# Four graph layers on one core: rows of x in three buffers updated in place, another order of the first loads and of the parts

## The chip, the core and the metric

The kernel runs on one core of one Trainium2 chip. TensorE does the matrix products and the transposes, into the eight banks of the accumulation memory; VectorE (DVE), ScalarE (ACT) and GpSimd (POOL) do the work on elements; SyncE (SP) issues the transfers. The metric is device time in microseconds (us), lower is better.

## What is computed

Sixteen graphs of 512 nodes, with rows x (512 x 256) and a weight matrix adj (512 x 512) each, go through four layers. Each layer is `x = x + layer(relu(layernorm(x)), adj)`:

```python
# layer 0, three hops
e = leaky_relu(sj[:, None, :] + si[:, :, None] + ab, 0.2);  t = A * exp(e);  t = t / sum(t)
for k in range(3):
    H = H + Xk @ Wk[k] + bk[k];  Xk = t @ Xk
# layer 1
A = exp(leaky(8 * tanh((s_i + s_j) / 8), 0.1)) * adj;  out = (A / sum(A) * sum(adj)) @ x @ w
# layer 2, eight heads of 32
attn = softmax(q @ k.T * scale * (adj + adj));  out = (attn @ v) @ Wo + bo
# layer 3
out = relu(concat([x, adj @ x / deg]) @ W.T)
```

All data is float32. Large products are made of three products of rounded parts (high by high, high by low, low by high).

## The kernel before

The rows of a graph lie as four blocks of 128 nodes. Every piece of work is a part with a name, a number and a graph, and one list, built from the text `ORDER`, gives the order in which each engine runs its own parts. An entry such as `turn:27:2` is part 27 of `turn`, and the last number says by how many steps its graph lags behind: in step t it belongs to graph t - 2. `build_sequence` runs the whole text once a step, for t from 0 to 18, and leaves out the parts whose graph does not exist. So in one step the third layer of one graph, the softmax of the same graph and the first two layers of the next one are interleaved. Each engine follows the list strictly and waits on semaphores (`done[name]`) where a part needs another.

The parts that matter here, in the order of the data. Layer 0: `stats0`, `var0` (VectorE), `rstd0` (GpSimd), `norm0` (VectorE), `turn_h0` (TensorE, L440), `high0` (ScalarE, L575) and `low0` (VectorE, L792) give the turned rows in two rounded parts; `g_c` and `g_ab` multiply them with `wg` (L381); `si` and `si_copy` make a row of s; `e_pre`, `e_exp`, `alpha0`, `a_high0`, `a_low0` make the weights; `hop1` and `hop2` apply them. Layer 1: the same start, then `y` (L381), `y_copy` (ScalarE, L615 and L616: a column and 256 columns), `s1` and `s1_copy` (L428, L620), and for each of four blocks `t_tanh` (L625), `t_pre` (a leaky step, L629), `t_exp` (L632), `alpha1` (VectorE), `a_high1` (ScalarE, L605), `a_low1` (VectorE); `agg1` applies the weights (L413 to L420). Layer 2: `qk` and `v`, and then 32 tiles, each of which goes through `score` (TensorE, four tiles at a time, L499), `mask` (VectorE, product with adj and row maximum, L895), `negate` (GpSimd), `exp` (ScalarE, L659), `inverse` (VectorE, L900), `scale` (GpSimd, L729), `turn` (TensorE, four transposes, L506) and `p_copy` (ScalarE, L671); eight tiles are a `weight` (TensorE, L517) with its `ctx` (ScalarE, L679), and `out2` (L528), `x_out2` end the layer. Layer 3: `turn_h3`, `z` (L381, with `w3t`), `z_copy`, `adj3` (L401), `mix3`, `x3`, and `store`. `turn_adj` (L460) and `adj_copy` turn adj of the next graph.

The rows of x are loaded into `x_raw`, which layers 0 and 1 update; `x2` writes the sum of layer 1 into `x[g % 2]`, from which the store reads. `load_x` waits for the last `x2` of the graph before; the first `x2` waits for the store of two graphs before. At the start SyncE issues adj, x and then the weights one by one; VectorE waits for all of the first twelve (`s_raw`) before `weights0` (L927 to L949), which makes `wg` and what else layer 0 needs, and `g_c` waits for its end.

```python
ONCE = {("norm0", 3): [("weights0", 0)], ("g_bias", 3): [("weights1", 0)]}
```

Of the kernel before, what the change touches and what calls it, by code (L numbers as in the profile page):

```python
# [30 lines left out]
UNIT = 8  # L31

# [3 lines left out]
    stats0:0:1 turn_adj:2:1 high2:1:2 low2:1:2 mix3:2:3 adj_copy:0:1 x3:0:3 var0:0:1 adj_copy:1:1 rstd0:0:1  # L36
    stats0:1:1 var0:1:1 qk:0:2 stats0:2:1 stats0:3:1 x3:1:3 var0:2:1 rstd0:1:1 var0:3:1 deg:0:1 qk:1:2
    adj_copy:2:1 x3:2:3 rstd0:2:1 qk:2:2 q_out:0:2 mix3:3:3 norm0:0:1 norm0:1:1 norm0:2:1 q_low:0:2 turn_adj:3:1
    k_out:0:2 rstd0:3:1 k_low:0:2 norm0:3:1 turn_h0:0:1 score:0:2 turn_h0:1:1 turn_h0:2:1 q_out:1:2 deg:1:1
    q_low:1:2 mask:0:2 adj_copy:3:1 mask:1:2 x_bias:0:2 turn_h0:3:1 high0:0:1 negate:0:2 v:0:2 negate:1:2  # L40
    high0:1:1 low0:0:1 low0:1:1 exp:0:2 mask:2:2 v:1:2 negate:2:2 mask:3:2 inverse:0:2 v_out:0:2 score:1:2
    exp:1:2 negate:3:2 scale:0:2 v_out:1:2 g_c:0:1 exp:2:2 mask:4:2 qk:3:2 inverse:1:2 exp:3:2 negate:4:2
    mask:5:2 negate:5:2 exp:4:2 inverse:2:2 exp:5:2 turn:0:2 k_out:1:2 mask:6:2 g_c:1:1 g_bias:0:1 p_copy:0:2
    mask:7:2 inverse:3:2 scale:1:2 negate:6:2 scale:2:2 turn:1:2 inverse:4:2 score:2:2 k_low:1:2 scale:3:2
    turn:2:2 g_bias:1:1 mask:8:2 mask:9:2 g_c:2:1 negate:7:2 g_c:3:1 g_bias:2:1 g_bias:3:1 p_copy:1:2 exp:6:2
    turn:3:2 scale:4:2 inverse:5:2 negate:8:2 p_copy:2:2 mask:10:2 mask:11:2 exp:7:2 negate:9:2 exp:8:2
    scale:5:2 si:0:1 turn:4:2 inverse:6:2 scale:6:2 deg:2:1 exp:9:2 p_copy:3:2 inverse:7:2 score:3:2 scale:7:2
    mask:12:2 si_copy:0:1 p_copy:4:2 e_pre:0:1 g_ab:0:1 turn:5:2 e_pre:1:1 e_exp:0:1 turn:6:2 alpha0:0:1
    e_exp:1:1 inverse:8:2 g_copy:0:1 e_pre:2:1 alpha0:1:1 g_ab:1:1 a_high0:0:1 p_copy:5:2 e_pre:3:1 inverse:9:2
    negate:10:2 g_low:0:1 g_ab:2:1 mask:13:2 turn:7:2 a_low0:0:1 p_copy:6:2 e_exp:2:1 scale:8:2 g_copy:1:1  # L50
    mask:14:2 e_exp:3:1 mask:15:2 alpha0:2:1 g_copy:2:1 g_ab:3:1 negate:11:2 a_high0:1:1 negate:12:2 p_copy:7:2
    a_high0:2:1 negate:13:2 turn:8:2 negate:14:2 g_low:1:1 x_bias:1:2 alpha0:3:1 g_low:2:1 score:4:2 negate:15:2
    a_high0:3:1 g_copy:3:1 a_low0:1:1 scale:9:2 exp:10:2 a_low0:2:1 a_low0:3:1 g_low:3:1 inverse:10:2 exp:11:2
    p_copy:8:2 exp:12:2 scale:10:2 turn:9:2 inverse:11:2 mask:16:2 weight:0:2 mask:17:2 scale:11:2 p_copy:9:2
    exp:13:2 negate:16:2 negate:17:2 inverse:12:2 hop1:0:1 turn:10:2 hop1:1:1 mask:18:2 inverse:13:2 exp:14:2
# [948 lines left out]
```

## Time and profile before

| | before |
|---|---|
| time, median of 3 runs | 1632.78 us (1632.65 to 1634.37) |
| profiled run | 1633.13 us, span 1631.3 us |
| TensorE products busy | 1507.4 us (92%) |
| VectorE busy | 1263.0 us (77%) |
| ScalarE busy | 1189.2 us (73%) |
| GpSimd busy | 727.8 us (45%) |
| TensorE's mean granted clock | 0.967 |
| transfers | 39.71 MB, mean 24 GB/s |

The span runs from the first to the last instruction. Busy time is the time in which an engine executes anything; TensorE's instructions overlap, and their ends are modelled. The granted clock is a share of full speed, 2.4 GHz; its other level is 1.2 GHz. "Idle before" is what an engine waited ahead of an instruction, with the instruction that released it.

### The profile page before, as it was taken

To read this page: it belongs to the slowest core of one execution; us is meant where nothing else is said; L and a number is where in the kernel's file an instruction comes from. 1 tells how busy PE (TensorE), PEld (TensorE's weight loads), DVE (VectorE), ACT (ScalarE), POOL (GpSimd) and SP (SyncE) were. 2 spreads that over 40 slices of the span, in tenths; PEclk is the share of its full clock that TensorE was granted. 3 is DMA by queue.
4 is the path that set the end of the run, shared out by engine and by line. 5 is a ranking of instruction groups with operands and counts; after the bars stand their busy time and mean duration, and the time that the engine had idled before them with its cause. 6 is when DMAs were issued, how large, how long until landed. Compare 5 with 4: busy or idle time off the path is not lost.

```text
span 1631.3 us, 34788 instructions
## 1 busy us (share of the span) xinstructions
PE 1507.4 (92%) x11932; PEld 1259.6 (77%) x11932; DVE 1263.0 (77%) x3973; ACT 1189.2 (73%) x2765; POOL 727.8 (45%) x1607
## 2 busy tenths in 40 slices
...
DMA packets 30205, 39.71 MB, mean 24 GB/s; under 512 B 2000, under 2 KB 21456, under 8 KB 30032
## 3 DMA queue, kind: packets, MB, share of 16 engines
...
## 4 chain that ended last, share of the span: by engine, by line
PE 83%; ACT 8%; DVE 5%; issue 2%; DMA 1%; SPq 0%; POOL 0%; POOLq 0%; ACTq 0%; DVEq 0%
PE bank L381 26%; PE bank L506 13%; PE bank L517 7%; PE bank L401 7%; PE bank L499 6%; PE bank L413 6%; PE bank L420 6%; PE bank L419 6%; PE bank L528 3%; PE bank L440 3%; ACT alpha L625 2%; PE bank L460 2%; ACT scores L659 1%; DVE alpha L813 1%; DVE scores L895 1%
## 5 line engine op out<-in xcount | busy, mean ns | idle before, releaser
L729 POOL TENSOR_SCALAR scores<-scores,inverse 128x512 f32<-128x512 f32 x512 | 368.6, 726 | 150.6 <-DVE inverse L900 150.5
L895 DVE CUSTOM_DVE_ANT_0 scores<-bank,adj 128x512 f32<-128x512 f32 x512 | 339.0, 684 | 59.6 <-PE bank L499 36.4
L659 ACT ACTIVATE scores<-scores,minus_peak 128x512 f32<-128x512 f32 x512 | 376.2, 752 | 3.7 <-POOL minus_peak L724 1.7
L671 ACT COPY probs_t<-bank 128x512 f32<-128x512 f32 x512 | 285.8, 614 | 33.1 <-PE bank L506 33.1
L506 PE MATMUL bank<-ident,scores 128*128 128x128 f32 x2048 | 286.5, 275 | 6.7 <-POOL scores L729 3.5
L710 POOL TENSOR_SCALAR var_eps<-mean_var 128x1 f32<-128x1 f32 x256 | 62.2, 243 | 504.9 <-DVE mean_var L772 501.1
L506 PEld LDWEIGHTS bank<-ident,scores 128*128 128x128 f32 x2048 | 230.9, 140 | 56.9 <-issue 22.5
L575 ACT ACTIVATE ht<-bank 128x512 fp32r<-128x512 f32 x128 | 69.2, 592 | 190.8 <-PE bank L440 190.8
L724 POOL TENSOR_SCALAR minus_peak<-peak 128x1 f32<-128x1 f32 x512 | 113.3, 225 | 205.0 <-DVE peak L895 202.3
L381 PE MATMUL bank<-wg,ht 128*128 128x258 f32 (+1 forms) x768 | 163.0, 356 | 12.1 <-DVE dmax L949 11.6
L714 POOL TENSOR_TENSOR rstd<-var_eps,minus_half 128x1 f32<-128x1 f32 x256 | 152.6, 596 | 21.3
L381 PEld LDWEIGHTS bank<-wg,ht 128*128 128x128 f32 x768 | 121.0, 195 | 37.1 <-DVE dmax L949 11.9
L381 PE MATMUL bank<-w3t,ht 128*128 128x512 f32 x384 | 123.6, 493 | 24.5 <-ACT ht L575 24.5
L381 PEld LDWEIGHTS bank<-w3t,ht 128*128 128x128 f32 x384 | 94.4, 251 | 50.5 <-issue 27.8
L419 PE MATMUL bank<-value_low,alpha_high 128*128 128x256 f32 x512 | 129.9, 285 | 0.0
L420 PE MATMUL bank<-value_high,alpha_low 128*128 128x258 f32 x512 | 129.6, 285 | 0.0
L499 PE MATMUL bank<-k,q 32*128 32x512 f32 x1536 | 124.4, 424 | 5.1 <-DVE peak L895 4.7
L792 DVE SCALAR_TENSOR_TENSOR ht<-bank,ht 128x512 fp32r<-128x512 f32 x128 | 83.6, 685 | 55.2 <-ACT ht L575 54.9
L517 PE MATMUL bank<-probs_t,v 128*32 128x256 f32 x2048 | 123.8, 382 | 1.0 <-ACT probs_t L671 0.9
L401 PE MATMUL bank<-z,adj_t 128*128 128x256 f32 x512 | 115.6, 379 | 0.0
L659 ACT ACTIVATION_READ_ACCUMULATOR scores<-scores,minus_peak 128x1 f32 x512 | 113.4, 221 | 0.0
L900 DVE RECIPROCAL inverse<-sums 128x1 f32<-128x1 f32 x512 | 76.7, 156 | 40.5 <-ACT scores L659 39.3
...
## 6 DMA issues: line engine op xcount, KB each, us to landing
...
```

What stands on the lines that cost most here:

```text
L381: last = pe.matmul(to, left(a, c), right(b, c), start=(n == 0 and c == 0), stop=(n == 2 and c == DC - 1))
L401: last = pe.matmul(to, weights[:, j, i * P:(i + 1) * P], values[:, j, :], start=(j == 0), stop=(j == NT - 1))
L419: pe.matmul(to[:, 0:D], alpha_high[:, j, i * P:(i + 1) * P], low[:, j, 0:D], start=False, stop=False)
L420: last = pe.matmul(to[:, 0:width], alpha_low[:, j, i * P:(i + 1) * P], high[:, j, :], start=False, stop=(j == NT - 1))
L499: last = pe.matmul(to[head][:, :], q[a][mine, c, r * P:(r + 1) * P], k[b][mine, c, :], start=(n == 0), stop=(n == 2))
L506: last = pe.transpose(to[:, c * P:(c + 1) * P], scores[:, i % RING, c * P:(c + 1) * P], ident[:, :])
L517: last = pe.matmul(to[head * HD:(head + 1) * HD, 0:2 * P], v[:, c, lo:lo + HD], probs_t[:, i % 2, head, c, :], start=(c == 0), stop=(c == ...
L659: act.activation(scores[:, s, :], scores[:, s, :], ACT.Exp, bias=minus_peak[:, s:s + 1], accum_out=sums[:, s:s + 1]).then_inc(done["exp"], 1)
L671: act.copy(probs_t[:, unit % 2, head, :, half * P:(half + 1) * P], bank[b][:, :].rearrange("p (c n) -> p c n", n=P)).then_inc(done["p_copy ...
L714: pool.tensor_tensor(rstd[layer][:, i:i + 1], var_eps[:, layer, i:i + 1], minus_half[:, :], ALU.pow)\
L729: pool.tensor_scalar(scores[:, s, :], scores[:, s, :], inverse[:, s:s + 1], 0.0, ALU.mult, ALU.add)\
L895: dve.tensor_tensor_reduce(scores[:, s, :], bank[b][:, :], adj[par][:, r, :], MASK_SCALE, LOWEST, ALU.mult, ALU.max, peak[:, s:s + 1]).the ...
```

## The change

Three row buffers `x[g % 3]` take the place of `x_raw` and `x[g % 2]`; all layers update the rows in place. `x2` waits for no store any more; `load_x` waits for the store of three graphs before instead of `x2`. SyncE's first issues are x of graph 0, the layer 0 weights in three groups with a semaphore each, adj, and then the rest. The first rounding of the layer 0 weights (`wg[0]`, six copies) moves from VectorE to ScalarE, `weights0` is shorter, and a new part `bias0` after `low0:1` makes the constants that `g_bias` needs. The columns of `wg` hold the hops in the places that `K0_AT` names. `ORDER` is a new text with the same 528 parts; most of layer 0, the first part of layer 1 and of the softmax have a lag that is one smaller, so the step now begins in the middle of `y`. `FIRST` lists 47 parts of graph 0 that run ahead of step 0; `LAST` is empty. The instructions of all parts but `weights0` stay as they are.

```diff
@@ module level @@
+X_BUFFERS = 3
 ORDER = """
...
-    turn:30:2 turn:31:2 turn_h1:0:1 turn_h1:1:1 p_copy:28:2 norm1:2:1 norm1:3:1 p_copy:29:2 turn_h1:2:1
-    p_copy:30:2 turn_h1:3:1 p_copy:31:2 x_out2:0:2 high1:0:1 high1:1:1 low1:0:1 low1:1:1 weight:3:2 y:0:1
-    stats3:0:2 y:1:1 ctx:3:2 y_copy:0:1 var3:0:2 stats3:1:2 var3:1:2 dinv:0:2 y_copy:1:1 y:2:1 y_low:0:1
-    y_copy:2:1 y:3:1 out2:1:2 y_copy:3:1 rstd3:0:2 y_low:1:1 s1:0:1 y_low:2:1 s1_copy:0:1 x3:3:3 t_tanh:0:1
-    t_tanh:1:1 rstd3:1:2 norm3:0:2 norm3:1:2 x_out2:1:2 stats3:2:2 turn_h3:0:2 var3:2:2 turn_h3:1:2 t_tanh:2:1
-    stats3:3:2 var3:3:2 rstd3:2:2 norm3:2:2 rstd3:3:2 norm3:3:2 turn_h3:2:2 t_pre:0:1 t_pre:1:1 turn_h3:3:2
-    t_exp:0:1 high3:0:2 low3:0:2 high3:1:2 low3:1:2 alpha1:0:1 t_exp:1:1 t_tanh:3:1 t_pre:2:1 a_high1:0:1
-    t_pre:3:1 z:0:2 t_exp:2:1 alpha1:1:1 y_low:3:1 z:1:2 store:0:3 a_low1:0:1 t_exp:3:1 alpha1:2:1 a_high1:1:1
-    a_high1:2:1 alpha1:3:1 a_low1:1:1 a_high1:3:1 a_low1:2:1 z:2:2 a_low1:3:1 z:3:2 z_copy:0:2 agg1:0:1 inv2:0:1
...
-    turn_h2:3:1 high2:0:1 low2:0:1 adj3:2:2 adj3:3:2 turn_adj:0:0 turn_adj:1:0
+    load_adj:0:0 inverse:29:2 exp:30:2 negate:31:2 y:1:1 y:2:1 y_copy:0:1 y_copy:1:1 y:3:1 turn:27:2 y_low:0:1
+    exp:31:2 y_copy:2:1 inverse:30:2 y_copy:3:1 inverse:31:2 scale:29:2 turn:28:2 s1:0:1 y_low:1:1 turn:29:2
+    p_copy:27:2 out2:0:2 p_copy:28:2 store:0:3 s1_copy:0:1 load_x:0:0 p_copy:29:2 scale:30:2 x_out2:0:2
+    t_tanh:0:1 y_low:2:1 t_tanh:1:1 stats3:0:2 t_tanh:2:1 t_pre:0:1 turn:30:2 scale:31:2 p_copy:30:2 t_pre:1:1
+    stats3:1:2 turn:31:2 p_copy:31:2 t_exp:0:1 y_low:3:1 weight:3:2 var3:0:2 rstd3:0:2 t_exp:1:1 alpha1:0:1
+    t_pre:2:1 t_tanh:3:1 norm3:0:2 t_exp:2:1 t_pre:3:1 var3:1:2 stats0:0:0 var0:0:0 alpha1:1:1 stats0:1:0
+    a_high1:0:1 alpha1:2:1 a_low1:0:1 t_exp:3:1 ctx:3:2 a_high1:1:1 out2:1:2 alpha1:3:1 turn_h3:0:2 a_high1:2:1
+    a_low1:1:1 a_low1:2:1 rstd0:0:0 a_high1:3:1 a_low1:3:1 rstd3:1:2 x_out2:1:2 stats3:2:2 var3:2:2 agg1:0:1
+    stats3:3:2 rstd3:2:2 norm3:1:2 var3:3:2 inv2:0:1 scale2:0:1 agg1:1:1 var0:1:0 rstd3:3:2 turn_h3:1:2
+    norm3:2:2 x2:0:1 norm3:3:2 stats0:2:0 turn_h3:2:2 turn_h3:3:2 stats2:0:1 agg1:2:1 inv2:1:1 high3:0:2
...
+    var0:3:0 norm0:0:0 adj3:1:2 norm0:1:0 adj3:2:2 mix3:0:2 adj3:3:2 turn_adj:0:0 high2:0:1 low2:0:1 high2:1:1
+    rstd0:2:0 low2:1:1 x3:0:2 adj_copy:0:0 rstd0:3:0 qk:0:1 norm0:2:0 qk:1:1 turn_h0:0:0 norm0:3:0 turn_h0:1:0
...
+    scale:23:1 negate:26:1 norm1:0:0 inverse:24:1 turn:22:1 p_copy:20:1 weight:1:1 turn:23:1 norm1:1:0 rstd1:3:0
+    norm1:2:0 exp:25:1 p_copy:21:1 exp:26:1 p_copy:22:1 ctx:1:1 negate:27:1 turn_h1:0:0 norm1:3:0 p_copy:23:1
+    turn_h1:1:0 turn_h1:2:0 turn_h1:3:0 inverse:25:1 high1:0:0 score:7:1 scale:24:1 inverse:26:1 high1:1:0
+    scale:25:1 exp:27:1 mask:28:1 mask:29:1 low1:0:0 low1:1:0 negate:28:1 inverse:27:1 scale:26:1 turn:24:1
+    p_copy:24:1 negate:29:1 exp:28:1 mask:30:1 weight:2:1 turn:25:1 turn:26:1 deg:3:0 inverse:28:1 scale:27:1
+    exp:29:1 ctx:2:1 p_copy:25:1 negate:30:1 scale:28:1 y:0:0 mask:31:1 p_copy:26:1
+"""
+FIRST = """
+    load_adj:0:0 load_x:0:0 stats0:0:0 var0:0:0 stats0:1:0 rstd0:0:0 var0:1:0 stats0:2:0 var0:2:0 rstd0:1:0
+    stats0:3:0 var0:3:0 norm0:0:0 norm0:1:0 rstd0:2:0 rstd0:3:0 norm0:2:0 turn_h0:0:0 norm0:3:0 turn_h0:1:0
+    turn_h0:2:0 turn_h0:3:0 high0:0:0 high0:1:0 low0:0:0 low0:1:0 g_c:0:0 g_c:1:0 g_bias:0:0 g_bias:1:0 g_c:2:0
+    g_c:3:0 g_bias:2:0 g_ab:0:0 g_bias:3:0 turn_adj:0:0 adj_copy:0:0 deg:0:0 turn_adj:1:0 adj_copy:1:0 deg:1:0
+    turn_adj:2:0 adj_copy:2:0 deg:2:0 turn_adj:3:0 adj_copy:3:0 deg:3:0
+"""
+K0_AT = (2 * D, 0, D)
...
-ONCE = {("norm0", 3): [("weights0", 0)], ("g_bias", 3): [("weights1", 0)]}
+ONCE = {("norm0", 3): [("weights0", 0)], ("low0", 1): [("bias0", 0)], ("g_bias", 3): [("weights1", 0)]}
...
 def build_sequence():
-    tokens = [(name, int(i), int(lag)) for name, i, lag in (word.split(":") for word in ORDER.split())]
-    steps = B + max(lag for _, _, lag in tokens)
+    first, period, last = parts_of(FIRST), parts_of(ORDER), parts_of(LAST)
+    placed = set(first + last)
+    middle = [(name, i, t - lag) for t in range(B + max(lag for _, _, lag in period)) for name, i, lag in period]
+    middle = [part for part in middle if 0 <= part[2] < B and part not in placed]
     sequence = []
...
+    for name, i, g in first + middle + last:
+        sequence.append((name, i, g))
+        if g == 0:
+            sequence += [(n, k, 0) for n, k in ONCE.get((name, i), [])]
     return sequence
@@ gnn_program @@
-        x = [sb(f"x{i}", [P, NT, D]) for i in range(2)]
-        x_raw = sb("x_raw", [P, NT, D])
+        x = [sb(f"x{i}", [P, NT, D]) for i in range(X_BUFFERS)]
...
+            with nc.allow_non_contiguous_dma(reason="small vectors, once"):
+                sp.dma_start(x[0][:, :, :], x_v[0]).then_inc(s_x_in[0], 16)
+                sp.dma_start(raw_k0.rearrange("p k c n -> p (k c) n"), Wk0.rearrange("k (c p) n -> p (k c) n", p=P))\
+                    .then_inc(s_raw_k, 16)
+                sp.dma_start(raw_v0, Wv0.rearrange("(c p) n -> p c n", p=P)).then_inc(s_raw_v, 16)
+                sp.dma_start(raw_aw, aw0.rearrange("n o -> o n").to_broadcast([P, 2 * D])).then_inc(s_raw_v, 16)
+                sp.dma_start(raw_bk0.rearrange("p k n -> p (k n)"), rows(bk0.rearrange("k n -> (k n)"), K0 * D))\
+                    .then_inc(s_raw_b, 16)
+                sp.dma_start(raw_bv0, rows(bv0, D)).then_inc(s_raw_b, 16)
+                sp.dma_start(raw_ab, rows(ab0, 1)).then_inc(s_raw_b, 16)
+                sp.dma_start(adj[0][:, :, :], adj_v[0]).then_inc(s_adj_in[0], 16)
+                sp.dma_start(raw_w1, w1.rearrange("(c p) n -> p c n", p=P)).then_inc(s_raw_w1, 16)
+                sp.dma_start(raw_a1, rows(a1, D)).then_inc(s_raw_w1, 16)
...
             for name, i, g in SEQUENCE:
                 par = g % 2
+                if name in ("load_x", "load_adj") and g == 0:
+                    continue
                 if name == "load_x":
-                    sp.wait_ge(done["x2"], at("x2", NT - 1, g - 1))
-                    sp.dma_start(x_raw[:, :, :], x_v[g]).then_inc(s_x_in, 16)
-                    if g == 0:
-                        weights()
+                    sp.wait_ge(s_stored[g % X_BUFFERS], 16 * (g // X_BUFFERS))
+                    sp.dma_start(x[g % X_BUFFERS][:, :, :], x_v[g]).then_inc(s_x_in[g % X_BUFFERS], 16)
                 elif name == "load_adj":
                     sp.wait_ge(done["mask"], at("mask", TILES - 1, g - 2))
                     sp.wait_ge(done["turn_adj"], at("turn_adj", NT - 1, g - 2))
...
                     sp.dma_start(adj[par][:, :, :], adj_v[g]).then_inc(s_adj_in[par], 16)
                 elif name == "store":
                     sp.wait_ge(done["x3"], at("x3", NT - 1, g))
-                    sp.dma_start(out_v[g], x[par][:, :, :]).then_inc(s_stored[par], 16)
-            for par in range(2):
-                sp.wait_ge(s_stored[par], 16 * B // 2)
+                    sp.dma_start(out_v[g], x[g % X_BUFFERS][:, :, :]).then_inc(s_stored[g % X_BUFFERS], 16)
+            for i in range(X_BUFFERS):
+                sp.wait_ge(s_stored[i], 16 * len(range(i, B, X_BUFFERS)))
...
@@ block.scalar @@
+            act.wait_ge(s_raw_k, 16)
+            for n in range(K0):
+                for c in range(DC):
+                    act.copy(wg[0][:, c, K0_AT[n]:K0_AT[n] + D], raw_k0[:, n, c, :]).then_inc(s_k_high, 1)
@@ block.vector @@
...
                 elif name == "x2":
-                    if i == 0:
-                        dve.wait_ge(s_stored[par], rounds(g - 2))
                     b = BANKS_OF["agg1", i, g][0][0]
                     dve.wait_ge(done["scale2"], at("scale2", i, g))
-                    dve.scalar_tensor_tensor(out=x[par][:, i, :], in0=bank[b][:, 0:D], scalar=rs2[:, i:i + 1],
-                                             in1=x_raw[:, i, :], op0=ALU.mult, op1=ALU.add).then_inc(done["x2"], 1)
+                    dve.scalar_tensor_tensor(out=x_g[:, i, :], in0=bank[b][:, 0:D], scalar=rs2[:, i:i + 1],
+                                             in1=x_g[:, i, :], op0=ALU.mult, op1=ALU.add).then_inc(done["x2"], 1)
...
                 elif name == "weights0":
-                    dve.wait_ge(s_raw, 16 * RAW_LOADS)
...
+                    dve.wait_ge(s_k_high, K0 * DC)
+                    for n in range(K0):
+                        for c in range(DC):
+                            mine = slice(K0_AT[n], K0_AT[n] + D)
+                            dve.tensor_tensor(wg[1][:, c, mine], raw_k0[:, n, c, :], wg[0][:, c, mine].bitcast(F32),
+                                              ALU.subtract).then_inc(s_prep, mark())
+                    dve.wait_ge(s_raw_v, 32)
                     for c in range(DC):
                         dot(col[:, 0, c:c + 1], raw_v0[:, c, :], raw_aw[:, 0:D])
                         dot(col[:, 1, c:c + 1], raw_v0[:, c, :], raw_aw[:, D:2 * D])
+                    two = slice(3 * D, 3 * D + 2)
+                    dve.tensor_copy(wg[0][:, :, two], col[:, 0:2, :].rearrange("p n c -> p c n"))\
+                        .then_inc(s_prep, mark())
+                    dve.wait_ge(s_prep, prepared[0])
+                    dve.tensor_tensor(wg[1][:, :, two], col[:, 0:2, :].rearrange("p n c -> p c n"),
+                                      wg[0][:, :, two].bitcast(F32), ALU.subtract).then_inc(done["weights0"], 1)
+                elif name == "bias0":
+                    dve.wait_ge(s_raw_b, 48)
                     for n in range(2):
                         dot(dots[:, n:n + 1], raw_bv0, raw_aw[:, n * D:(n + 1) * D])
                     dve.tensor_tensor(dots[:, 2:3], dots[:, 0:1], dots[:, 1:2], ALU.add).then_inc(s_prep, mark())
...
                     dve.wait_ge(s_prep, prepared[0])
                     dve.tensor_tensor(e_const[:, :], dots[:, 2:3], raw_ab, ALU.add).then_inc(s_prep, mark())
                     dve.tensor_tensor(bias0[:, :], bias0[:, :], raw_bk0[:, 2, :], ALU.add).then_inc(s_prep, mark())
-                    pairs = []
...
-                    split_columns(pairs)
                     dve.wait_ge(s_prep, prepared[0])
-                    dve.memset(dmax[:, 0:1], 0.0).then_inc(done["weights0"], 1)
+                    dve.memset(dmax[:, 0:1], 0.0).then_inc(done["bias0"], 1)
                 elif name == "weights1":
+                    dve.wait_ge(s_raw_w1, 32)
```

## Rows read from the trace of the kernel before

**Rows 1.** Stretches: us, each engine's busy time (instructions), granted clock, DMA share, GB/s.

```profile
380.80:478.67 97.87, 93.20 (x746) 78.08 (x745) 77.86 (x244) 74.08 (x172) 45.64 (x101) 0.97 0.07 23
478.67:575.47 96.80, 92.14 (x746) 77.35 (x745) 77.84 (x244) 73.98 (x172) 45.64 (x101) 0.98 0.07 23
```

**Rows 2.** TensorE's waits from 380.80 to 478.67: total us, times, longest.

```profile
PE bank L440 <- DVE z L786: 2.4, 2, 2.0
PE bank L381 <- ACT ht L575: 1.5, 1, 1.5
PE bank L428 <- DVE g L805: 0.3, 1, 0.3
```

**Rows 3.** TensorE in order of time: start us, us, engine, line, what, count [idle before].

```profile
448.87 1.47 PE L506 MATMUL bank<-ident,scores 128*128 128x128 f32 x12
...
451.21 1.93 PE L517 MATMUL bank<-probs_t,v 128*32 128x256 f32 x32
453.08 3.15 PE L381 MATMUL bank<-wy,ht 128*128 128x258 f32 x24
456.06 0.59 PE L528 MATMUL bank<-wo_t,ctx 128*128 128x256 f32 x2
...
457.79 0.60 PE L428 MATMUL bank<-ident,s 128*128 128x128 f32 x4
...
463.66 8.32 PE L381 MATMUL bank<-w3t,ht 128*128 128x512 f32 x24 [1.54 <-ACT ht L575]
...
485.35 1.47 PE L460 MATMUL bank<-ident,adj 128*128 128x128 f32 x12
```

**Rows 4.** ScalarE in order of time, same columns, from 446 on.

```profile
446.50 0.73 ACT L659 ACTIVATE scores<-scores,minus_peak 128x512 f32<-128x512 f32 x1
...
447.22 2.03 ACT L671 COPY probs_t<-bank 128x512 f32<-128x512 f32 x4
...
451.33 1.09 ACT L575 ACTIVATE ht<-bank 128x512 fp32r<-128x512 f32 x2 [0.26 <-PE bank L440]
...
456.33 0.37 ACT L616 CAST value_high<-bank 128x256 fp32r<-128x256 f32 x1
458.43 0.59 ACT L620 COPY u<-bank 128x512 f32<-128x512 f32 x1 [1.73 <-PE bank L428]
459.05 1.95 ACT L625 ACTIVATE alpha<-u,s 128x512 f32<-128x512 f32 x3
460.90 1.13 ACT L629 ACTIVATE alpha<-alpha 128x512 f32<-128x512 f32 x2
...
467.16 1.65 ACT L605 CAST alpha_high<-alpha 128x512 fp32r<-128x512 f32 x3
468.71 1.07 ACT L684 COPY z<-bank 128x512 f32<-128x512 f32 x2
```

**Rows 5.** All loads of x: from issue to landing.

```profile
DMA to landing us min/median/max: 3.6/3.8/6.6
```

**Rows 6.** All engines at the start, in order of time, same columns.

```profile
6.56 3.65 PE L460 MATMUL bank<-ident,adj 128*128 128x128 f32 x16 [6.56 <-DMA adj<-in_adj_dram]
...
7.95 0.43 DVE L768 BATCH_NORM_STATS2 stats<-x_raw 128x6 f32<-128x256 f32 x1 [7.95 <-DMA x_raw<-in_x_dram]
...
16.97 0.17 DVE L927 MEMSET z<- 128x128 f32 x1 [4.31 <-DMA probs_t<-in_L_gnn_bk_dram]
...
24.96 1.23 PE L381 MATMUL bank<-wg,ht 128*128 128x258 f32 x4 [11.55 <-DVE dmax L949]
...
32.14 1.11 PE L428 MATMUL bank<-ident,s_i 128*128 128x128 f32 x4 [0.71 <-DVE g L805]
```

**Rows 7.** TensorE in order of time: y of the first and last graph, qk.

```profile
67.54 5.50 PE L381 MATMUL bank<-wy,ht 128*128 128x258 f32 x24 [1.35 <-ACT ht L575]
...
1523.77 3.15 PE L381 MATMUL bank<-wy,ht 128*128 128x258 f32 x24
...
1554.79 4.47 PE L381 MATMUL bank<-ht,wqkv 128*128 128x512 f32 x18
```

More of the change, by code:

```diff
@@ L31 @@
 UNIT = 8
+X_BUFFERS = 3
 ORDER = """
[L36 to L55, printed above, removed]
@@ L61 @@
-    p_copy:16:2 mask:22:2 inverse:18:2 negate:19:2 negate:20:2 u_high:2:1 u_high:3:1 scale:18:2 turn:17:2
-    mask:23:2 p_copy:17:2 u_low:2:1 exp:19:2 u_low:3:1 negate:21:2 exp:20:2 inverse:19:2 negate:22:2 x_bias:2:2
-    weight:1:2 scale:19:2 score:6:2 negate:23:2 exp:21:2 turn:18:2 mask:24:2 mask:25:2 inverse:20:2 x_bias:3:2
-    hop2:0:1 inverse:21:2 mix2:0:1 ctx:1:2 turn:19:2 hop2:1:1 exp:22:2 mask:26:2 negate:24:2 scale:20:2
-    scale:21:2 negate:25:2 inverse:22:2 scale:22:2 exp:23:2 p_copy:18:2 p_copy:19:2 x1:0:1 turn:20:2 stats1:0:1
@@ new lines @@
+    low0:0:0 low0:1:0 score:0:1 turn_adj:3:0 mask:0:1 negate:0:1 g_c:0:0 exp:0:1 mask:1:1 negate:1:1 mask:2:1
+    mask:3:1 exp:1:1 g_c:1:0 inverse:0:1 adj_copy:3:0 g_bias:0:0 g_bias:1:0 negate:2:1 g_c:2:0 score:1:1
+    negate:3:1 mask:4:1 scale:0:1 inverse:1:1 exp:2:1 qk:2:1 g_c:3:0 turn:0:1 g_bias:2:0 exp:3:1 mask:5:1
+    mask:6:1 scale:1:1 g_ab:0:0 turn:1:1 g_bias:3:0 negate:4:1 negate:5:1 q_out:1:1 negate:6:1 inverse:2:1
+    exp:4:1 exp:5:1 p_copy:0:1 scale:2:1 mask:7:1 si:0:0 exp:6:1 inverse:3:1 g_ab:1:0 q_low:1:1 x_bias:1:1
@@ new lines @@
+    p_copy:4:1 a_low0:2:0 negate:10:1 a_high0:3:0 scale:6:1 v_out:0:1 g_low:3:0 exp:7:1 a_low0:3:0 inverse:7:1
+    turn:5:1 negate:11:1 p_copy:5:1 v:1:1 score:3:1 mask:12:1 scale:7:1 exp:8:1 turn:6:1 deg:1:0 hop1:0:0
+    hop1:1:0 v_out:1:1 sum1:0:0 exp:9:1 sum1:1:0 hop1:2:0 turn:7:1 inv1:0:0 inverse:8:1 scale:8:1 mask:13:1
+    mix1:0:0 mask:14:1 inv1:1:0 inverse:9:1 sum1:2:0 exp:10:1 x_bias:2:1 exp:11:1 negate:12:1 inverse:10:1
+    u_high:0:0 negate:13:1 scale:9:1 p_copy:6:1 mix1:1:0 mask:15:1 inv1:2:0 negate:14:1 turn:8:1 hop1:3:0
```

125 lines of the change are left out of this document (56 added, 69 removed).

## Prediction

> **What bounds the kernel now.** I read the table of stretches first [rows 1]. The kernel runs in steps, one graph further each; in the middle two lengths alternate, 97.87 and 96.80 us, mean 97.33, and in each TensorE is busy for 93.2 or 92.1 us, ScalarE for 74. The reader is to see that TensorE has 4.7 us idle in a step and that its granted clock is 0.97 or 0.98, so a small part of each step runs at the lower of its two levels. The table of waits of one step [rows 2] says where the idle time lies: 2.4 us at the turning of h in layer 3 (it waits for VectorE's normalised rows), 1.5 us right behind it (ScalarE's relu), the rest in crumbs. Then the instructions of TensorE in order of time [rows 3]: y of layer 1 begins at 453.08, the row s1 at 457.79, then come the two waits, z runs from 463.66 and takes 8.32 us, then agg1, adj3 and turn_h2, and turn_adj of the next graph ends the series at 485.35. I call 453.08 to 485.35 the first part of a step (32.3 us here, in a long step; the short ones have 1.06 us less TensorE time, which is the whole difference, and I put it on z, whose waits stand ahead of it; so 31.7 on average) and what remains the second part: 97.33 - 31.7 = 65.6 us. So the step is bound by TensorE, with two real waits, both in the first part.
>
> ScalarE in that first part [rows 4] is the view on which all turns. It does y_copy, s1_copy, four tanh, four leaky steps, four exp and the roundings a_high1, and ends them at 468.71, 15.6 us after y began. It does almost no softmax work there: the copies of the turned probabilities are over before. It sat idle 1.73 us ahead of s1_copy alone. TensorE has z to do while ScalarE prepares agg1's weights.
>
> **The change part by part.**
>
> Order, first part. The new order carries the last softmax tiles of a graph past y: behind turn 26 and y:0 come turns 27 to 31, weight:3 and out2:0, which stood ahead of y before. And it puts agg1 ahead of z. Both count against ScalarE's queue, which is served in order. Between turn_h1:3 and the last a_high1 it now holds, by rows 4: two relu of h1 1.1 us, five exp at 0.72 (446.50 to 447.22) 3.6, eight probability copies at 0.51 (2.03 for four) 4.1, two ctx copies 0.7 (as half a probability copy and some more), four y_copy at 0.44 (0.37 and a one-column product) 1.7, s1_copy 0.6, four tanh at 0.62 (459.05 to 460.90 for three) 2.5, four leaky steps and four exp at 0.55 4.4, four roundings at 0.52 (467.16 to 468.71 for three) 2.1: 20.8 us, of which 5.8 stand ahead of y_copy:0. TensorE reaches y:0 after score:7, weight:2 (1.9) and three turns (1.5), some 4 us after turn_h1:3, so y_copy:0 starts 2 us after y begins and a_high1:3 ends about 2 + 15 = 17 us after y began, 1.4 us later than before.
>
> What has TensorE to do until then? y 2.98 (453.08 to 456.06), five turns at 0.49 (1.47 for three) 2.4, s1 0.6, two out2 at 1.73 (456.06 to 457.79) 3.5, weight 1.9, one turn_h3 0.3 [rows 3]: 11.7 us. So about 5 us of waiting stand there, in place of the 3.9 removed: at weight:3 (p_copy:31 lies behind tanh and a leaky step) and at out2:1 (ctx:3 lies behind the third leaky exp). Queued behind out2:1 on TensorE is everything else. After a_high1:3 VectorE makes the last a_low1, and agg1:0 ends at about y + 18.6. From there TensorE runs without a gap but for three turn_h3 (0.6 us of work, about 0.6 of waiting for rstd3, since x_out2:1 has only just come): what lay from 463.66 to 485.35, 21.7 us or 21.2 in the mean step, less agg1:0 (1.4), plus 1.2: 21.0. This carries the lowered clock of z at its present price; nothing shows a shorter or a longer one. First part after: 18.6 + 21.0 = 39.6 us, between 38.8 (y_copy:0 at y + 1.2) and 40.5 (each small wait 0.3 us longer).
>
> Order, second part. It loses the five turns, weight:3 and out2:0, 2.4 + 1.9 + 1.7 = 6.0 us: 65.6 - 6.0 = 59.6. Of the idle 4.7 us only 0.8 lie there [rows 1, 2], so the new order can win between 0 and, if the unlisted crumbs go too, 1.7 us; it could also lose up to 0.5, as ScalarE is the fuller engine there. I take 0.5 won, near the listed ones: 59.1.
>
> Step after: 39.6 + 59.1 = 98.7 us, against 97.33; with the ends 97.9 and 100.1.
>
> Row buffers. Three buffers replace x_raw and the pair x; the arithmetic instructions are the same in number and shape, so nothing on VectorE or GpSimd. The wait of x2 for a finished store goes; it is not among the waits. In its place load_x waits for the store that stands just ahead of it on SyncE, which itself stands behind load_adj. In the first part: adj issued about 1.6 us after y began (it waits for mask 31), the store 0.5 later and landed within 6.6 (the longest landing of a half-megabyte transfer of x, the one behind the adj load), then x 3.8 [rows 5, 6]: x is there at about y + 12.6. Its first reader, stats0:0, stands on VectorE behind alpha1:0, which needs the first leaky exp at about y + 11.3, and rstd3: y + 12. Cost zero to 0.6 us, and not on the path, as ScalarE wants alpha1:1 only 3 us later. If that cover is gone, alpha1:1 to 3, x_out2:1 and a_low1 behind it come late: a rival below.
>
> First loads and weights. Before, VectorE stands until 16.97 for the last of twelve weight loads, works on the weights until 24.96, and TensorE's first product waits 11.6 us for it [rows 6]. Now x is issued first, six of the twelve roundings go to ScalarE (idle then), and bias0 leaves the path. x, which waited behind the megabyte of adj until 7.95, lands some 3 us earlier; the norm0 behind it end near 9.5, then six subtractions at about 0.4, four dots at about 0.5 and small ones (within the 8 us that held twenty large ones) let g_c start near 14.5, 10 us earlier. Part is given back: the four turn_adj, 3.7 us at 6.56, when TensorE had nothing to do [rows 6], now stand ahead of si. So si comes at 32.1 - 10.0 + 3.7 = 25.8: 6.3 us won, between 4 and 9. y of graph 0 moves from 67.54 [rows 7] to 61.2.
>
> **The sum.** From y of graph 0 there are fifteen steps to y of graph 15. The first lacks layer 3 and the softmax end of an earlier graph; y to turn_h2 has no z then; I take it 6 us short, between 4 and 8 (before it is 3.7 us short: 1523.77 - 67.54 - 14 x 97.33 = 93.6 [rows 7]). The end: before, graph 15 has its qk at 1554.79 and the span ends at 1631.3, 76.5 us later. After: 39.6 for the first part, 76.5 less 1.1, since scores start after two qk products in place of three: 115.0. Sum: 61.2 - 6 + 15 x 98.7 + 115.0 = 1650.7 us of span. The profiled run has 1.8 around its span (1633.13 to 1631.3) and lies 0.35 above the median, so 1652 us. The step that leaves the time as it is: (1631.3 - 170.2) / 15 = 97.4; head and end cancel, and each us of the step is 15 us.
>
> **The rivals.**
> Faster: the interleaving pays. ScalarE's idle time in the first part (1.73 us before s1_copy) is filled with softmax copies, TensorE's two waits shrink below what they were, and without them the clock stays up. For it: the 4.7 us idle, and that the clock is not at its upper level all through the step [rows 1]. Against it: 20.8 us of ScalarE queue over 11.7 of TensorE's. It decides from a first part below 38.3. With half of the idle time gone, a step of 95.5: 170.2 + 15 x 95.5 + 1.5 = 1604 us. The Trainium skill, "Perfetto Trace Analysis", Optimization Strategy, advises to interleave regimes whose fullest engine differs; by that rule this rival is the forecast, and the trace shows such regimes, but not that the ScalarE chain has room.
> Slower still: x comes late. If the store's landing takes 2 us more beside the adj load, VectorE stands at stats0:0 and a_high1:3 follows: 2 us a step, 100.7: 1682 us. For it: the two transfers are issued within 0.5 us; against: 3 us of slack.
> No change: the second part wins 1.7 us, the first loses that much; a step of 97.4, 1633 us.
>
> **How the numbers follow.** Forecast (1640 to 1673) 0.47, faster rival 0.31, late x 0.11, no change 0.11. About 0.2%, 3.3 us, is what a measurement of this kernel tells from no change. The no-change case puts 0.07 inside that and 0.02 on each side; the forecast's lower end adds 0.02 inside: faster 0.33, same 0.09, slower 0.58. The range leaves out half of the faster rival below 1604 and the worse half of the late x: 1604 to 1680.
>
> **What would show it.** Right: waits of TensorE at out2 for ctx and at weight for the probability copies, 4 to 6 us a step; ScalarE without gaps from turn_h1 to a_high1; about 39.6 us from y to the end of adj3; steps near 98.7; first g_c near 14.5. Wrong: steps under 97.4, TensorE's waits at weight and out2 under 3 us, or a clock that no longer falls; then the price of ScalarE's queue was mis-sized. VectorE waiting for the x load would show the third case.

## The result, and the profile after

The changed kernel takes 1623.27 us (1620.35 to 1624.32) beside 1633.08 us (1632.65 to 1634.37) of the kernel before, a ratio of 0.9936, 95% interval [0.9919, 0.9953]: 0.6% faster, where 1652 us and a slower kernel were forecast.

| us | before | after |
|---|---|---|
| span of the profiled run | 1631.3 | 1622.5 |
| y of graph 0 begins | 67.5 | 58.6 |
| first step | 93.8 | 89.65 |
| mean of the next fourteen steps | 97.31 | 97.08 |
| from y of graph 15 to the end | 107.5 | 115.1 |
| TensorE's mean granted clock (share of 2.4 GHz) | 0.967 | 0.974 |

A step runs from the beginning of one y to that of the next, and "y + 12" below means 12 us after y began. The balance of the span is -8.9 (start), -4.2 (first step), -3.3 (fourteen steps) and +7.6 (end): -8.8 us. The start in order of time, which [rows 6, 7] show before, looks so after:

```profile
4.87 0.43 DVE L794 BATCH_NORM_STATS2 stats<-x 128x6 f32<-128x256 f32 x1 [4.87 <-DMA x<-in_x_dram]
...
14.02 7.51 PE L402 MATMUL bank<-wg,ht 128*128 128x258 f32 x30 [3.64 <-DVE wg L967]
21.37 1.91 PE L481 MATMUL bank<-ident,adj 128*128 128x128 f32 x16
23.12 0.60 PE L449 MATMUL bank<-ident,s_i 128*128 128x128 f32 x4
...
58.62 3.78 PE L402 MATMUL bank<-wy,ht 128*128 128x258 f32 x16 [1.35 <-ACT ht L600]
```

The first product waits 3.64 us in place of 11.55, and si comes 9 us earlier. Three steps in the table of stretches (columns as in [rows 1]), then TensorE's waits and one of VectorE's in the first of them (as in [rows 2]):

```profile
633.20:730.54 97.34, 92.16 (x747) 77.35 (x746) 75.35 (x245) 73.65 (x173) 45.98 (x101) 0.98 0.08 23
...
827.76:924.42 96.66, 91.87 (x748) 77.42 (x746) 75.49 (x245) 73.53 (x173) 45.89 (x101) 0.98 0.08 23
...
1021.72:1118.31 96.59, 90.95 (x748) 76.20 (x746) 75.43 (x245) 73.47 (x173) 45.84 (x101) 1.00 0.08 23
```

```profile
PE bank L549 <- ACT v L704: 2.6, 1, 2.6
PE bank L538 <- ACT probs_t L696: 1.2, 1, 1.2
PE bank L527 <- DVE value_low L853: 0.7, 1, 0.7
PE bank L461 <- DVE z L811: 0.4, 1, 0.4
...
DVE stats L794 <- DMA x<-in_x_dram: 1.8, 1, 1.8
```

The waits for ctx (2.6 us, at out2:1) and for p_copy (1.2 us, at weight:3) are there as forecast. TensorE in order of time (compare z in [rows 3]):

```profile
633.20 3.13 PE L402 MATMUL bank<-wy,ht 128*128 128x258 f32 x24
...
647.35 0.67 PE L549 MATMUL bank<-wo_t,ctx 128*128 128x256 f32 x2 [2.58 <-ACT v L704]
...
649.06 1.06 PE L549 MATMUL bank<-wo_t,v 128*128 128x256 f32 x2
...
650.19 1.21 PE L434 MATMUL bank<-value_high,alpha_high 128*128 128x258 f32 x4
...
652.42 0.64 PE L434 MATMUL bank<-value_high,alpha_high 128*128 128x258 f32 x4
...
658.13 5.67 PE L402 MATMUL bank<-w3t,ht 128*128 128x512 f32 x24
...
671.42 0.60 PE L481 MATMUL bank<-ident,adj 128*128 128x128 f32 x4
```

TensorE still falls to its lower level, but now in the second half of out2:1 and at the start of agg1 (1.06 us where such a pair takes 0.59 otherwise, 1.21 where four take 0.64). z runs at the upper level: 5.67 us, against 8.32 before.

Last, the chain of waits in the same step (start us, us, what). The forecast went through the engines' queues and did not follow this one:

```profile
633.97 0.59 DVE scores L918
634.60 0.37 SPq L371
635.01 7.48 DMA out_dram<-x
642.50 3.62 DMA x<-in_x_dram
646.14 0.44 DVE stats L794
...
646.79 0.57 DVE alpha L894
...
651.30 0.61 DVE x L929
...
654.53 0.42 DVE z L811
655.00 0.44 PE bank L461 x2
```

The last mask of a graph lets SyncE issue the next adj; the store is issued 0.4 us behind it and lands 7.5 us later; load_x waits for that store; stats0 waits for x; and behind stats0 on VectorE stand alpha1, x_out2:1 (L929) and norm3 (L811), for which TensorE's turn_h3 (L461) waits. The chain does not pass through agg1:0, so the lowered stretch there costs nothing here: the steps from 827.76 and from 1021.72 have the same wait of 1.1 us for x and take 96.66 and 96.59 us, although agg1:0 ends at y + 19.2 in the first and, at the upper level, at y + 17.9 in the second. Where the wait for x is longest, 2.5 us, the step takes 97.95. Over the run, transfers make up 7% of the changed kernel's chain and 1% of that of the kernel before.

### The profile page after: what moved, and what is told of

Read it like the earlier page. It is cut to its first block, busy times and chain, and to the rows that moved or that the text cites. A ratio compares the mean times of both kernels' runs of the same rounds, so it can differ in the third digit from the quotient of the medians.

```text
span 1622.5 us, 34761 instructions
## 1 busy us (share of the span) xinstructions
PE 1497.5 (92%) x11932; PEld 1248.7 (77%) x11932; DVE 1225.3 (76%) x3961; ACT 1184.1 (73%) x2771; POOL 732.5 (45%) x1607
## 4 chain that ended last, share of the span: by engine, by line
PE 71%; DVE 8%; DMA 7%; ACT 7%; issue 2%; POOL 2%; SPq 0%; POOLq 0%; DVEq 0%; ACTq 0%
PE bank L402 22%; PE bank L527 11%; PE bank L520 7%; PE bank L422 7%; PE bank L434 5%; PE bank L441 5%; PE bank L440 5%; DMA out_dram<-x 5%; PE bank L538 4%; PE bank L461 3%; DMA x<-in_x_dram 3%; PE bank L481 2%; ACT probs_t L696 2%; ACT scores L684 2%; DVE alpha_low L843 2%
## 5 line engine op out<-in xcount | busy, mean ns | idle before, releaser
L527 PE MATMUL bank<-ident,scores 128*128 128x128 f32 x2048 | 292.7, 277 | 16.0 <-DVE value_low L853 11.2
L696 ACT COPY probs_t<-bank 128x512 f32<-128x512 f32 x512 | 293.4, 598 | 7.4 <-PE bank L527 7.4
L527 PEld LDWEIGHTS bank<-ident,scores 128*128 128x128 f32 x2048 | 226.7, 140 | 85.6 <-issue 48.0
L736 POOL TENSOR_SCALAR var_eps<-mean_var 128x1 f32<-128x1 f32 x256 | 67.6, 264 | 315.1 <-DVE mean_var L798 310.2
L538 PE MATMUL bank<-probs_t,v 128*32 128x256 f32 x2048 | 129.8, 396 | 19.2 <-ACT probs_t L696 19.2
L794 DVE BATCH_NORM_STATS2 stats<-x 128x6 f32<-128x256 f32 x256 | 104.5, 419 | 27.5 <-DMA x<-in_x_dram 25.8
L538 PEld LDWEIGHTS bank<-probs_t,v 128*32 128x32 f32 x2048 | 65.6, 112 | 63.0 <-DVE value_low L853 21.0
L684 ACT ACTIVATION_READ_ACCUMULATOR scores<-scores,minus_peak 128x1 f32 x512 | 110.1, 215 | 0.0
L434 PE MATMUL bank<-value_high,alpha_high 128*128 128x258 f32 x512 | 94.8, 305 | 14.4 <-ACT alpha_high L630 14.3
L619 ACT COPY adj_t<-bank 128x512 f32<-128x512 f32 x64 | 35.6, 591 | 98.1 <-PE bank L481 98.1
```

Of the source, the lines that this page charges most:

```text
L434: pe.matmul(to[:, 0:width], alpha_high[:, j, i * P:(i + 1) * P], high[:, j, :], start=(j == 0), stop=False)
L527: last = pe.transpose(to[:, c * P:(c + 1) * P], scores[:, i % RING, c * P:(c + 1) * P], ident[:, :])
L538: last = pe.matmul(to[head * HD:(head + 1) * HD, 0:2 * P], v[:, c, lo:lo + HD], probs_t[:, i % 2, head, c, :], start=(c == 0), stop=(c == ...
L684: act.activation(scores[:, s, :], scores[:, s, :], ACT.Exp, bias=minus_peak[:, s:s + 1], accum_out=sums[:, s:s + 1]).then_inc(done["exp"], 1)
L696: act.copy(probs_t[:, unit % 2, head, :, half * P:(half + 1) * P], bank[b][:, :].rearrange("p (c n) -> p c n", n=P)).then_inc(done["p_copy ...
```

## Experiments

Each time was taken in turn with the kernel before on the same chip; the ratios are to it, with 95% intervals.

**Which part of the change gives the time.** Two kernels build it up. `e1_head` has the new first loads, `weights0` and `FIRST`, with the old order and the old buffers; `e2_head_buffers` adds the three row buffers and lacks only the new order. Against the changed kernel, cut:

```diff
 ORDER = """
-    load_adj:0:0 inverse:29:2 exp:30:2 negate:31:2 ...
+    stats0:0:1 turn_adj:2:1 high2:1:2 low2:1:2 ...
@@ e1_head also @@
-        x = [sb(f"x{i}", [P, NT, D]) for i in range(X_BUFFERS)]
+        x = [sb(f"x{i}", [P, NT, D]) for i in range(2)]
+        x_raw = sb("x_raw", [P, NT, D])
...
```

> The kernel before with one part of the change alone: first loads in the new order, six roundings on ScalarE, weights0 split, the first graph's parts of layer 0 placed ahead of the rest. Old order of a step, x_raw and the pair of x buffers kept. Theory (the time won is won at the start): y of graph 0 starts about 9 us earlier, near 58.6, every step keeps its 97.3, the end keeps its 107.5; so 1624, as fast as the whole change, and the new order is worth about nothing in sum. Rival (the new order wins and the start is lost again in the first step): 1630 to 1634, the new order then worth 7 to 10 us.

> The changed kernel with the old order of a step: new first loads and weights and the three row buffers, so that it differs from the changed kernel in the order alone. Theory: the buffers move nothing, since the wait that goes was on no path and load_x stands behind the same store: same as the head alone within 2 us, 1624; in every step VectorE may wait for x up to 2 us off the path. Rival (the buffers win, as x is there earlier): steps under 97.0 and 1618 or less. Rival (late x costs): steps of 98 to 99 and 1640.

Measured: e1_head 1624.07 us, 0.9945 [0.9932, 0.9959]; e2_head_buffers 1624.43 us, 0.9945 [0.9933, 0.9958]. In e1_head y of graph 0 begins at 57.6, the steps keep 97.32 and the end 107.5: the start alone gives 9 us. The buffers give nothing that can be told from zero, and with the old order VectorE waits for x once in the whole run, for the first x at the start:

```profile
DVE stats L794 <- DMA x<-in_x_dram: 4.7, 1, 4.7
```

So the new order, as it stands, is worth nothing that can be told from zero: its shorter steps (-4.2 in the first, -3.3 in the others) pay for its longer end (+7.6).

**What the lowered clock costs in the kernel before.** `e3_dead_before` fills the two waits ahead of z (2.0 and 1.5 us) with dead products, which nobody reads: four ahead of turn_h3:2, three ahead of z:0. Against the kernel before, cut:

```diff
+            def dead(to, count):
+                for _ in range(count):
+                    pe.matmul(to, ident[:, :], wo_t[:, 0, :], start=True, stop=True)
...
+                    if layer == 3 and i == 2:
+                        dead(to_h[0][:, 2 * P:4 * P], 4)
...
+                    if i == 0:
+                        dead(to[:, 0:D], 3)
```

> The kernel before with seven dead products of 256 columns a step on TensorE, put into the two waits ahead of z (four ahead of turn_h3:2, in the 2.0 us wait for norm3; three ahead of z:0, in the 1.5 us wait for ScalarE's relu); their values are overwritten. It prices the lowered clock by itself. Theory (z is long because TensorE was idle ahead of it): z goes from 8.32 and 7.25 us to about 5.7, the granted clock of a step to 1.00, a step to 95.2, time near 1601. Rival (the clock is lowered wherever in the step, or z is long for another reason): z stays above 7, the dead products cost up to 0.5 us a step, 1633 to 1641.

Measured: 1599.87 us, 0.9796 [0.9783, 0.9810], steps of 95.22. TensorE in order of time, and the stretch of that step:

```profile
452.51 1.89 PE L375 MATMUL bank<-wo_t,ident 128*128 128x256 f32 x8
454.67 0.44 PE L446 MATMUL bank<-ident,z 128*128 128x128 f32 x2 [0.26 <-DVE z L795]
...
455.81 1.46 PE L375 MATMUL bank<-wo_t,ident 128*128 128x256 f32 x6
457.42 5.78 PE L385 MATMUL bank<-w3t,ht 128*128 128x512 f32 x24
```

```profile
446.92:542.15 95.23, 93.69 (x762) 78.63 (x758) 77.86 (x245) 73.71 (x172) 45.60 (x100) 1.00 0.07 23
```

What TensorE waits for comes no earlier (z begins at y + 10.5, before at y + 10.6); the waits are only filled. z takes 5.78 us and the clock stays at 1.00. So the lowered clock cost the kernel before 2.1 us a step and 3.3 us at the end, 33 us in all. The forecast carried it along as fixed.

**The same in the changed kernel.** `e4_dead_after` puts seven such products into its waits: two ahead of weight:3, five ahead of out2:1.

> The changed kernel with seven dead products of 256 columns a step on TensorE: two ahead of weight:3 (1.2 us wait for p_copy), five ahead of out2:1 (2.6 us wait for ctx). Theory (ScalarE's queue bounds the first part, the clock is only half of the tale): out2:1 and agg1:0 run at the upper level, the granted clock is 1.00, but agg1 still begins when the last a_high1 is there, so a step is 96.6 as in the two steps that had the upper level throughout: 1617. Rival (the lowered clock is the whole loss): 3.4 us at half the clock give back 1.7 us a step, 95.4, time 1598. Rival (the dead products outlast the waits): 1625 to 1635.

Measured: 1628.87 us, 0.9972 [0.9960, 0.9983], more than the change without them, steps of 97.22. The first two forecasts failed. The time lies in the range of the third, but the dead products do not outlast the long wait in a step: out2:1 begins at y + 14.06 with them, at y + 14.15 without. The clock is up, and the time is not down:

```profile
633.60:730.79 97.19, 94.63 (x761) 78.53 (x760) 75.38 (x245) 73.60 (x173) 45.84 (x101) 1.00 0.07 23
```

Its chain of waits gave the reason, which the changed kernel's own chain has too:

```profile
635.42 7.12 DMA out_dram<-x
642.55 3.80 DMA x<-in_x_dram
646.37 0.44 DVE stats L802
```

Here the load of x sets the first part, whatever the clock does. (In the profiled runs this kernel takes 3.2 us more than the change itself, in the medians 5.6. Its end is 1.4 us longer, where the dead products do hold up the out2:1 of the last graph, and its steps 0.14 us; in two of them VectorE waits 2.8 and 3.4 us for x. Why x came later there stays open.)

**Store and load of x out of the way.** `e5_x_early` moves them on SyncE to the end of a step, behind the last x3; the other engines' orders stay. `e6_early_dead` is the same with the dead products of e4. Against the changed kernel, cut:

```diff
-    p_copy:27:2 out2:0:2 p_copy:28:2 store:0:3 s1_copy:0:1 load_x:0:0 p_copy:29:2 ...
+    p_copy:27:2 out2:0:2 p_copy:28:2 s1_copy:0:1 p_copy:29:2 ...
...
-    exp:29:1 ctx:2:1 p_copy:25:1 negate:30:1 scale:28:1 y:0:0 mask:31:1 p_copy:26:1
+    exp:29:1 ctx:2:1 p_copy:25:1 negate:30:1 scale:28:1 y:0:0 mask:31:1 p_copy:26:1 store:0:2 load_x:0:-1
```

> The changed kernel with one edit on SyncE alone: the store of the finished graph and the load of the next x stand at the end of a step, behind x3, instead of behind the adj load at its start; every other engine's order is unchanged. In the changed kernel the chain of each step runs through mask 31, the adj issue, the store (7.5 us), the x load (3.6 us) and stats0, so VectorE stands 1.8 us at stats0 with alpha1 behind it. Theory (late x sets the first part): the wait at stats0 goes, ScalarE's waits for alpha1 (1.1 us) go, agg1:0 ends 1.2 to 1.8 us earlier, a step is 95.3 to 95.9, time 1597 to 1605. Rival (ScalarE's queue sets it; x was on the chain by a hair): a_high1:3 still ends near y + 16.9, step 96.6 to 97.0, time 1616 to 1622.

> The kernel of the previous label with the seven dead products of e4_dead_after (two ahead of weight:3, five ahead of out2:1). In e4_dead_after they kept the clock up and won nothing, as the x load set agg1. Theory: with x early, out2:1 (1.06 us a piece at the lower level against 0.59) and agg1:0 (1.21 against 0.64) are on the chain, so the dead products win 0.4 to 0.8 us a step on top of the early x: 1590 to 1598. Rival (ScalarE's queue alone sets agg1): the same time as without them, within 3 us. Rival (dead products outlast the shortened waits): 3 to 8 us slower.

Measured: e5_x_early 1605.63 us, 0.9828 [0.9815, 0.9842]; e6_early_dead 1604.72 us, 0.9824 [0.9811, 0.9837]. Moving the store and the load gains 17.6 us; so moved, the new order is worth 18.8 us over the old one of e2_head_buffers. The landing of all sixteen stores, in the changed kernel and in e5_x_early, and two steps of the latter:

```profile
DMA to landing us min/median/max: 2.9/6.9/8.1
```

```profile
DMA to landing us min/median/max: 2.9/2.9/3.6
```

```profile
243.37:340.40 97.03, 92.04 (x748) 77.25 (x746) 75.61 (x245) 73.35 (x173) 46.00 (x101) 0.98 0.07 23
...
531.63:627.26 95.63, 90.45 (x747) 76.12 (x746) 75.51 (x245) 73.35 (x173) 46.00 (x101) 1.00 0.07 23
```

A store away from the adj load lands in 2.9 us. The Trainium skill, "DMA: Bandwidth & Descriptors", Queues, rings and completion order, says that each transfer engine works off the descriptors of one issuer's queue in ring order; the 7.5 us of a half-megabyte store issued 0.4 us behind a megabyte agree with that. VectorE no longer waits for x in any step, and in the step from 531.63 agg1:0 ends at y + 17.6, not 19.2. But the early x is not the whole of the gain. In ten of the fourteen steps behind the first the clock is at 1.00, and a step takes 95.6 us; in the other four it falls as in the changed kernel, and a step takes 96.5 to 97.0 us with x in time. The late x and the lowered clock each hold a step near 97 us, and only where both are gone does it take 95.6. With the clock held up in both kernels, the early x is worth 24.2 us (e4_dead_after to e6_early_dead, steps of 97.22 and 95.62).

The dead products bring the mean step of e5_x_early from 95.94 to 95.62, 4.5 us in all, and lose most of it in the first step (0.8 us) and at the end (1.9 us, where they hold up the out2:1 of the last graph). The time is that of the first rival (ScalarE's queue alone), but the run does not show its cause, since in most steps there was no lowered clock to give back. TensorE's waits are the same 0.7, 1.2 and 2.6 us that go with a fall in the changed kernel; why the clock mostly stays up here stays open.

**What ScalarE's queue costs.** `e8_after_copies` and `e9_early_copies` put two copies that nobody reads on ScalarE ahead of the third tanh, in the changed kernel and in e5_x_early; `e11_copies_dead` is e9 with the dead products of e6. The edit, cut:

```diff
...
                 elif name == "t_tanh":
+                    if i == 2:
+                        act.wait_ge(s_spare, 2 * g)
+                        for n in range(2):
+                            act.copy(spare[:, n, :], wo_t[:, n, 0:112]).then_inc(s_spare, 1)
```

> The changed kernel with two spare copies of 112 columns on ScalarE ahead of the third tanh of every step (some 0.5 us in all, by the 0.37 us of a copy of 256 columns and the 0.2 us of a one-column product); nothing reads them. It asks what ScalarE's queue is worth where x comes late. Theory (the x load sets agg1:0 here, ScalarE has about 1 us of slack in its waits for alpha1): a step grows by 0 to 0.2 us, 1623 to 1626. Rival (ScalarE's queue sets the first part here): a step grows by all of it, 0.5 us, 1630 to 1632.

> The kernel e5_x_early with the same two spare copies. Theory (with x early ScalarE's queue sets agg1:0): a step grows by the whole 0.4 to 0.6 us, 95.6 to 96.1, time 1612 to 1615, so that the same edit costs 6 to 9 us here and 0 to 3 in the changed kernel. Rival (something else bounds the first part): within 2 us of 1605.6.

> The kernel e9_early_copies (x early, two spare copies on ScalarE, 1621 us) with the seven dead products of e6_early_dead, to part its 15.6 us over e5_x_early into ScalarE's queue and the clock: the copies took 0.36 us, and in two of three steps the granted clock fell to 0.98 or 0.96, in steps of 96.9 and 97.4 us against 96.0 at 1.00. Theory (queue 0.36 us a step, the rest the clock): the clock is 1.00 and every step 96.0, time 1609 to 1612. Rival (all of it is ScalarE's queue, the clock is a bystander): 1618 to 1624.

Measured: e8 1625.45 us, 0.9954 [0.9941, 0.9966], steps of 97.06 as against the changed kernel's 97.08: ScalarE has room there.

e9 1621.28 us, 0.9924 [0.9910, 0.9937], 15.6 us over e5_x_early, about twice what was expected. The copies took 0.36 us a step, and the lower clock came back; three steps in a row, as stretches:

```profile
439.59:535.61 96.02, 90.45 (x747) 76.15 (x746) 75.49 (x245) 73.67 (x175) 45.87 (x101) 1.00 0.07 23
535.61:632.52 96.91, 91.81 (x747) 77.44 (x746) 75.51 (x245) 73.67 (x175) 45.92 (x101) 0.98 0.07 23
632.52:729.87 97.35, 92.91 (x747) 77.52 (x746) 75.50 (x245) 73.67 (x175) 46.01 (x101) 0.96 0.07 23
```

In the third, weight:3, behind a wait of 1.55 us where e5_x_early has 1.18, takes 2.90 us where it takes 1.93 at the upper level:

```profile
642.52 2.90 PE L540 MATMUL bank<-probs_t,v 128*32 128x256 f32 x32 [1.55 <-ACT probs_t L702]
```

e11, with the same copies and the clock held up, takes 1610.53 us, 0.9865 [0.9849, 0.9881], every step of the middle near 96.0:

```profile
531.67:627.62 95.95, 93.97 (x761) 78.37 (x760) 75.51 (x245) 73.66 (x175) 45.87 (x101) 1.00 0.07 23
```

So of the 15.6 us some 5 are ScalarE's queue and some 10.7 are the clock (e9 less e11). With x early and the clock up on both sides, the mean step grows from 95.62 (e6) to 95.98 (e11): by the whole 0.36 us of the copies. There, and not in the changed kernel, ScalarE's queue sets the step.

**Work off ScalarE.** `e10_early_less` hands y_copy's four one-column products in e5_x_early to VectorE, in a new part `sy`. Against the changed kernel, cut:

```diff
...
-                    act.wait_ge(done["y"], at("y", i, g))
-                    act.mul(s8[:, i:i + 1], bank[b][:, D:D + 1], 0.125)
+                    act.wait_ge(done["sy"], at("sy", i, g))
...
+                elif name == "sy":
...
+                    dve.tensor_scalar(s8[:, i:i + 1], bank[b][:, D:D + 1], 0.125, None, ALU.mult).then_inc(done["sy"], 1)
```

> The kernel e5_x_early with work taken off ScalarE: the four one-column products of y_copy (0.17 to 0.23 us each, 0.25 apart) go to VectorE, which is idle ahead of y_low; y_copy then waits for them as well. Theory (ScalarE's queue sets agg1:0): up to 1.0 us a step is won, less about 0.3 for the added hand-over at y_copy:0: a step near 94.9, time 1593 to 1598. Rival (the hand-over eats it, or VectorE's chain of alpha_low and rstd3 takes over): within 3 us of 1605.6.

Measured: 1605.98 us, 0.9835 [0.9822, 0.9849], no gain. The chain of waits around y, first of e5_x_early, then of e10_early_less:

```profile
533.92 0.71 ACT scores L684 x2
534.69 0.27 ACT value_high L641
535.29 1.02 ACT probs_t L696 x2
```

```profile
532.08 2.90 PE bank L402 x24
535.20 0.37 ACT value_high L640
535.57 0.98 ACT probs_t L695 x2
```

With less to do, ScalarE still cannot end the fourth y_copy earlier: it now waits for the end of y on TensorE and for VectorE's product behind it. y takes ScalarE's place in the chain, the tanh begin at y + 5.5 in both kernels, and a_high1:3 ends at y + 15.6 in both.

**Both gains without the new order.** `e7_head_dead` is e1_head with the dead products of e3.

> The kernel before with the new first loads and weights (e1_head) and the seven dead products ahead of z (e3_dead_before) together: the new order and the row buffers left out. If the two gains lie in different places they add: -9.0 and -33.2, so 1591, 31 us under the changed kernel with its order. Rival (the earlier start moves a step's waits): 1595 to 1600.

Measured: 1590.72 us, 0.9739 [0.9725, 0.9752]. The two gains add up, and this version beats both kernels: 2.0% under the changed one, with the old order and the old buffers. A step of it:

```profile
532.83:628.07 95.24, 93.70 (x763) 78.62 (x759) 77.88 (x245) 73.71 (x172) 45.57 (x100) 1.00 0.08 23
```

With the clock held up in both, the new order with x early (e6_early_dead) is 14.0 us slower than the old one: its steps take 95.62 us against 95.23 and its end 115.9 against 104.3, and its first step wins back 3.4. So the 18.8 us that the new order won over the old one are gone once the clock is held up in both.

## Why the prediction was wrong

**The start was right.** g_c begins at 14.02 (forecast 14.5), y of graph 0 at 58.6 (61.2). The 2.6 us that were missing are mostly the four turn_adj: priced at 3.7 us by [rows 6], where TensorE had done nothing before them, they took 1.91 behind 7.5 us of products. The first step came out 7.4 us short, not 6.

**ScalarE's queue was read right as a cause, and oversized.** TensorE's waits in the first part came out at 4.9 us, forecast 5; 3.8 of them stand at the two places named, where 4 to 6 were to show. But where x doesn't interfere (e5_x_early), a_high1:3 ends at y + 15.6, as before the change, not 17, and agg1:0 at y + 17.6, not 18.6. In the changed kernel they ended at y + 16.9 and y + 19.2. That this is near the forecast is chance: it comes from the wait for x and from the lowered clock (with the clock held up and x nearly as late, e4_dead_after, agg1:0 ends at y + 18.4).

**The late x got a chance of 0.11 and was there.** Forecast were x at y + 12.6 and its reader at y + 12. x came at y + 12.9, but VectorE was ready for stats0 at y + 11.2 and stood 1.8 us. The mechanism and its place were those of that rival, its price was 1.1 us a step (e5_x_early), or 1.6 with the clock held up on both sides (e4 and e6), not 2. "3 us of slack" was wrong: alpha1:1 to 3 follow behind stats0 within 3.4 us, each with an a_high1 waiting for it.

**The step that failed is the clock.** "This carries the lowered clock of z at its present price" is the term that was mis-sized. From the end of agg1:0 to the first turn_adj 21.0 us were forecast and 19.0 measured, nearly all of the difference in z, 5.67 us instead of 7.3 to 8.3. The first part so took 38.2 us and not 39.6, in spite of agg1:0 ending 0.6 us later than forecast. The new order puts the waits ahead of out2:1 and agg1:0, so the lowered stretch falls on work that has time there, as the x load sets what follows (e4_dead_after, and the two steps above with the same wait for x). And the price of the clock in the kernel before, 33 us by e3_dead_before, is more than any change that the forecast counted (20 us for the steps, 6 for the start). The clock was in [rows 1], and z's 8.32 us in [rows 3]; the forecast moved the waits from z to other work and left their price on z.

**Second part and end were right:** 59.1 us from turn_adj to y, as forecast; an end of 115.1 us, forecast 115.0. The sum of the miss: fifteen steps at 97.1 for 98.7 are -24 us, the start -2.6, the shorter first step -1.4; together the 28 us between the span forecast and the one measured.

**The rivals.** "The interleaving pays" would have shown as shorter waits of TensorE; they grew from 3.9 to 4.9 us. The first part did come out below the mark set for this rival, 38.3 us, at 38.2, but by z's clock. The time won came from the start. Steps under 97.4 us, the forecast's own sign of being wrong, came too.

The Trainium skill, "Perfetto Trace Analysis", Optimization Strategy, says to find the gaps of the engine in question and what signals their end. Here the end of the gap alone did not name the bound: the largest gap is ended by ScalarE's ctx, yet filling it (e4) or lengthening ScalarE's queue (e8) did not move the step by 0.2 us; the chain of waits named the transfer.
